# A late group of tokens is routed in seven tile bodies in place of ten, turned through another PSUM bank

## The edit

The rows of the late group q = 1 are transposed into YR, the PSUM bank of the turned y, in body 1 and not into RB in body 2. VectorE modulates them (h2) instead of ScalarE. Each further piece moves to an earlier body. The eight row scatters go two by two behind the y scatters of bodies 5 to 8, where they were one behind each of bodies 8 to 13 and two behind 14; waits that spaced the y scatters of those bodies are dropped. The work on the table of tiles starts in body 6 and not in body 9.

| piece of group q = 1 | engine | body before | body after |
|---|---|---|---|
| normalize | VectorE | 1 | 0 |
| transpose (late_turn) | TensorE | 2 | 1 |
| modulate (late_h2) | ScalarE, then VectorE | 3 | 1 |
| logits | TensorE | 3 | 2 |
| transpose back (late_back) | TensorE | 5 | 2 |
| late_top | VectorE | 4 | 2 |
| late_exp | ScalarE | 5 | 4 |
| late_rows | ScalarE | 6 | 3 |
| late_score, late_best | VectorE | 6 | 4 |
| late_which, late_choice | VectorE | 7 | 5 |
| late_prefix | TensorE | 8 | 5 |
| late_places, all_counts | VectorE | 9 | 6 |
| row scatters | GpSimd | 8 to 14 | 5 to 8 |

```diff
--- before.py
+++ after.py
@@ -1376,7 +1376,7 @@
         gb_all = sb("gb_all", [P, NB, M])
         phase[0] = experts = ExitStack()
         GATE_STEPS = 8
-        LATE_AT = {n: (n - 8,) for n in range(8, 14)} | {14: (6, 7)}
+        LATE_AT = {n: (2 * n - 10, 2 * n - 9) for n in range(5, 9)}
         tile_x = early_x + [sb(f"tile_x{k}", [P, BIG // P, RW]) for k in range(EARLY, SLOTS)]
         place_y = [sb(f"place_y{k}", [P, BIG // P], I32) for k in range(2 * SLOTS)]
         x_hi = [sb(f"x_hi{k}", [P, BIG], F16) for k in range(2)]
@@ -1455,7 +1455,7 @@
 
             def body(n, live):
                 LOAD, _, _, _, _ = live
-                if n == 10:
+                if n == 7:
 
                     sp.wait_ge(S["table_step"], COUNT_STEPS)
                     for expert in range(E):
@@ -1558,12 +1558,6 @@
                     second = n in LATE_AT
                     wait(pool, "y_step", 2 * (i + 1))
                     for s in range(width(i) // P):
-                        if second and s == 1:
-                            wait(pool, "x_hi_done", n + 3)
-                        elif second and s == 2:
-                            wait(pool, "gelu_done", FC * (n + 1) + 2)
-                        elif second and s == 3:
-                            wait(pool, "hid_hi_done", 2 * (n + 1) + 1)
                         pool.indirect_dma_start(
                             out=y_rows, out_offset=bass.IndirectOffsetOnAxis(ap=place_y[i % (2 * SLOTS)][:, s:s + 1], axis=0),
                             in_=y_out[at][:, s, :], in_offset=None, bounds_check=K * NTOK - 1, oob_is_err=False)\
@@ -1571,7 +1565,6 @@
                     if second:
                         pool.wait_ge(S["late_rows"], LATE)
                         pool.wait_ge(S["late_place"], 8)
-                        wait(pool, "hid_hi_done", 2 * (n + 1) + 2)
                         for k in LATE_AT[n]:
                             late_scatter(LG * K + k)
             tiles(body)
@@ -1597,15 +1590,6 @@
                 act.wait_ge(S["late_guess"], 1)
                 nc.scalar.activation(guess_l[:, :], ln_l[:, :], ACT.Exp, scale=-0.5).then_inc(S["late_guess"], 1)
 
-            def late_h2():
-
-                act.wait_ge(S["late_turned"], 1)
-                for k in range(2):
-                    b = NB - 2 + k
-                    nc.scalar.activation(h2_late[:, LATE - 2 + k, :], RB[:, k * T:(k + 1) * T], ACT.Identity,
-                                         scale=mod_t[:, 3, b:b + 1], bias=mod_t[:, 2, b:b + 1])\
-                        .then_inc(S["late_h2"], 1)
-
             def late_exp(q):
 
                 own = slice(q * LG, (q + 1) * LG)
@@ -1616,7 +1600,7 @@
 
                 act.wait_ge(S["late_back"], q + 1)
                 for k in range(2):
-                    turned = (DN, RB)[q][:, k * T:(k + 1) * T].rearrange("p (j t m) -> p j t m", j=1, t=TT)
+                    turned = (DN, YR)[q][:, k * T:(k + 1) * T].rearrange("p (j t m) -> p j t m", j=1, t=TT)
                     nc.scalar.activation(rows_l[:, 2 * q + k, :, :, 0:M], turned.to_broadcast([P, K, TT, M]),
                                          ACT.Copy).then_inc(S["late_rows"], 1)
 
@@ -1629,11 +1613,9 @@
                 _, T1, UPW, _, BACK = live
                 parity, other = n % 2, 1 - n % 2
                 if n == 3:
-                    late_h2()
-                elif n == 5:
+                    late_rows(1)
+                elif n == 4:
                     late_exp(1)
-                elif n == 6:
-                    late_rows(1)
                 elif n == 7:
                     late_tanh()
                 if BACK and n - 3 < NBIG:
@@ -1739,6 +1721,14 @@
                     nc.vector.tensor_scalar(xn_l[:, k, :], x_all[:, TT * (NB - 2) + k, :], mv2[k // TT][:, k % TT, 0:1],
                                             root_l[:, k:k + 1], ALU.subtract, ALU.mult).then_inc(S["late_xn"], 1)
 
+            def late_h2():
+
+                dve.wait_ge(S["late_turned"], 1)
+                for k in range(2):
+                    b = NB - 2 + k
+                    nc.vector.tensor_scalar(h2_late[:, LATE - 2 + k, :], YR[:, k * T:(k + 1) * T], mod_t[:, 3, b:b + 1],
+                                            mod_t[:, 2, b:b + 1], ALU.mult, ALU.add).then_inc(S["late_h2"], 1)
+
             logits = RB[:, 0:LG * E].rearrange("p (g e) -> p g e", e=E)
 
             def late_top(q):
@@ -1919,22 +1909,17 @@
                 parity, other = n % 2, 1 - n % 2
                 if n == 1:
                     late_places(0)
-                elif n == 4:
-                    late_top(1)
-                elif n == 6:
-                    late_score(1)
-                    late_best(1)
-                elif n == 7:
+                elif n == 5:
                     late_which(1)
                     late_choice(1)
-                elif n == 9:
+                elif n == 6:
                     late_places(1)
                     all_counts()
-                elif n == 10:
+                elif n == 7:
                     all_ends()
-                elif n == 11:
+                elif n == 8:
                     all_steps()
-                elif n == 12:
+                elif n == 9:
                     all_experts()
                     all_table()
                 elif n == 13:
@@ -1965,8 +1950,14 @@
                     late_best(0)
                     late_which(0)
                     late_choice(0)
+                    late_normal()
                 elif n == 1:
-                    late_normal()
+                    late_h2()
+                elif n == 2:
+                    late_top(1)
+                elif n == 4:
+                    late_score(1)
+                    late_best(1)
                 if UPW:
                     for k in range(2):
                         pair = slice(k * FC // 2, (k + 1) * FC // 2)
@@ -2030,15 +2021,15 @@
             def late_turn():
 
                 pe.wait_ge(S["late_xn"], 2 * TT)
-                pe.wait_ge(S["late_place"], 1)
                 for k in range(2 * TT):
-                    ins = nc.tensor.transpose(RB[:, k * P:(k + 1) * P], xn_l[:, k, :], ident[:, :])
+                    ins = nc.tensor.transpose(YR[:, k * P:(k + 1) * P], xn_l[:, k, :], ident[:, :])
                 ins.then_inc(S["late_turned"], 1)
 
             def late_logits(q):
 
                 if q == 1:
                     pe.wait_ge(S["late_h2"], 2)
+                    pe.wait_ge(S["late_place"], 1)
                 dst = RB[:, 0:LG * E]
                 both = br_sb[:, :].rearrange("p (o e) -> p o e", o=1).to_broadcast([1, 2, TT * E])
                 nc.tensor.matmul(dst, ones_row[:, :], both, start=True, stop=False)
@@ -2050,17 +2041,14 @@
 
             def late_back(q):
 
-                if q == 1:
-                    pe.wait_ge(S["late_less"], 2)
                 for k in range(2 * TT):
-                    ins = nc.tensor.transpose((DN, RB)[q][:, k * P:(k + 1) * P],
+                    ins = nc.tensor.transpose((DN, YR)[q][:, k * P:(k + 1) * P],
                                               h2_late[:, 2 * q + k // TT, k % TT * P:(k % TT + 1) * P], ident[:, :])
                 ins.then_inc(S["late_back"], 1)
 
             def late_prefix(q):
 
-                if q == 1:
-                    pe.wait_ge(S["late_rows"], LATE)
+                pe.wait_ge(S["late_less"], q + 1)
                 pe.wait_ge(S["late_counts"], 2 * (q + 1))
                 dst = RB[:, 0:LG * E]
                 earlier = (counts[LAST % 2], counts_l[0])[q]
@@ -2110,13 +2098,11 @@
                     fetch(n + 1)
                 if n == 1:
                     late_prefix(0)
+                    late_turn()
                 elif n == 2:
-                    late_turn()
-                elif n == 3:
                     late_logits(1)
+                    late_back(1)
                 elif n == 5:
-                    late_back(1)
-                elif n == 8:
                     late_prefix(1)
                 if n == 2:
                     pe.wait_ge(S["late_rows"], LATE // 2)
@@ -2143,6 +2129,8 @@
                     i = n - 3
                     wait(pe, "y_cols_done", parts_to(i + 1))
                     wait(pe, "y_step", 2 * i)
+                    if n == 3:
+                        pe.wait_ge(S["late_rows"], LATE)
                     for s in range(width(i) // P):
                         ins = nc.tensor.transpose(YR[:, s * M:(s + 1) * M], y_cols[i % 2][:, s * P:(s + 1) * P],
                                                   ident[:, :])
```

## What the kernel has to compute

```python
def moe(inputs, Wr, br, W1, b1, W2, b2):
    scores = softmax(inputs @ Wr + br)
    _, top_idx = top_k(scores, 2)
    mask = one_hot(top_idx, 8).sum(-2)
    weights = softmax(where(mask > 0, scores, -inf))
    hid = gelu(einsum('btc,ecd->bted', inputs, W1) + b1)
    expert_out = einsum('bted,edc->btec', hid, W2) + b2
    return einsum('bte,btec->btc', weights, expert_out)

h = layernorm(x) * (1 + ca) + sa
x = x + ga * attention(h)
h = layernorm(x) * (1 + cb) + sb
x = x + gb * moe(h, ...)
```

## Baseline

| | us |
|---|---|
| median of three runs (1094.2 to 1095.04) | 1094.59 |
| the profiled execution | 1093.83 |
| its span | 1092.0 |
| TensorE busy | 1005.3 (92%) |
| VectorE busy | 896.1 (82%) |
| ScalarE busy | 967.0 (89%) |
| GpSimd busy | 788.0 (72%) |
| scatters of y (y_rows), 142 | 155.2, mean 1093 ns |

### One profiled run, no edit

One profiled execution on the slowest core, in us unless ns is written; L12 is line 12 of the kernel. 1 busy time (PEld: TensorE's weight loads), 2 busy tenths in 40 slices (PEclk: granted clock), 3 DMA queues, 4 the chain that ended last, 5 costly groups with the idle time before them and its releaser, 6 DMA issues. The chain is left out here.

```text
span 1092.0 us, 27394 instructions
## 1 busy us (share of the span) xinstructions
PE 1005.3 (92%) x7294; PEld 781.5 (72%) x7294; DVE 896.1 (82%) x2757; ACT 967.0 (89%) x3517; POOL 788.0 (72%) x1197
## 2 busy tenths in 40 slices
PE   5899999999999999999999999999989999999700
PEld 3478888888888888888888888888865555579600
DVE  5778889988889998888888888888676997778736
ACT  6899999999999999999999999999779999999433
POOL 6665567787877778777777777777736677877743
PEclk9999999999999999999999999999999999999955
DMA  5320000001000000000000000000044333331167
GB/s 154 109 66 14 14 19 23 23 26 35 26 26 23 26 23 14 17 18 13 16 14 16 13 17 16 17 13 16 19 126 121 100 103 109 92 89 38 46 218 252
DMA packets 53849, 57.91 MB, mean 53 GB/s; under 512 B 8108, under 2 KB 42783, under 8 KB 53700
## 3 DMA queue, kind: packets, MB, share of 16 engines
q1 hardware_dynamic: 36612, 35.11, 10.9%
q0 software_dynamic: 8640, 16.87, 4.7%
q10 hardware_dynamic: 8448, 4.20, 1.3%
HBM read 33.08 MB, written 23.97 MB: 52 GB/s over the span
## 5 line engine op out<-in xcount | busy, mean ns | idle before, releaser
L753 ACT ACTIVATE squares<-unit 128x128 f32<-128x128 f32 x1024 | 273.3, 303 | 3.6 <-PE unit L1225 3.3
L565 POOL TENSOR_TENSOR roped<-roped,rope_b 128x512 f32<-128x512 f32 x132 | 175.0, 1326 | 92.3 <-DVE rope_b L1085 89.9
L753 ACT ACTIVATION_READ_ACCUMULATOR squares<-unit 128x1 f32 x1024 | 235.2, 236 | 0.0
L1567 POOL DMA_INDIRECT y_rows<-y_out,place_y x142 | 155.2, 1093 | 52.2 <-issue 40.5
L1085 DVE TENSOR_TENSOR rope_b<-unit,sin_sb 128x512 f32<-128x512 f32 x256 | 174.6, 682 | 14.6 <-ACT squares L753 12.4
L731 ACT ACTIVATE probs<-scores,rr 128x256 f32<-128x256 f32 x256 | 124.3, 486 | 43.2 <-issue 29.5
L1046 DVE SCALAR_TENSOR_TENSOR acc<-pv,den,acc 128x128 f32<-128x128 f32 x448 | 146.2, 341 | 0.3
L1312 PEld LDWEIGHTS unit<-ident_wr,roped 128*128 128x128 f32 x1024 | 117.4, 141 | 32.2 <-ACT k_t L770 11.6
L1312 PE MATMUL unit<-ident_wr,roped 128*128 128x128 f32 x1024 | 134.7, 275 | 2.1 <-POOL roped L565 2.0
L574 POOL TENSOR_TENSOR roped<-roped,rr 128x1024 f32<-128x1024 f32 x64 | 121.5, 1899 | 13.0 <-DVE roped L1120 12.2
L594 POOL DMA_INDIRECT x_rows<-rows,place x108 | 109.1, 1010 | 22.6 <-issue 19.9
(11 more groups left out here) (304 smaller groups left out, 3055.4 us busy)
## 6 DMA issues: line engine op xcount, KB each, us to landing
shared<-y_rows SPq DMA_DIRECT2D x16, 512.0 KB, 5.5
x_all<-in_L_attn_x SPq DMA_DIRECT2D x32, 128.0 KB, 2.2
h_late<-in_L_ffn_W SPq DMA_DIRECT2D x16, 256.0 KB, 3.4
out_x<-hidden ACTq DMA_DIRECT2D x16, 256.0 KB, 2.7
rope_b<-x_rows SPq DMA_DIRECT2D x13, 258.0 KB, 3.0
tile_x<-x_rows SPq DMA_DIRECT2D x12, 258.0 KB, 3.4
y_rows<-y_out,place_y POOLq DMA_INDIRECT x142, 2.5
ga_b<-mod_dram SPq DMA_DIRECT2D x32, 64.0 KB, 2.9
```

Of the source, the lines that this page charges most:

```text
L565: pool.tensor_tensor(out=roped[parity][:, u, heads], in0=roped[parity][:, u, heads], in1=rope_b[:, u % 2, heads], op=ALU.add)\
L753: nc.scalar.activation(squares[:, c * D:(c + 1) * D], UN[0][:, c * D:(c + 1) * D], ACT.Square, accum_out=ssq[parity][:, u * H + c:u * H + ...
L1567: pool.indirect_dma_start(out=y_rows, out_offset=bass.IndirectOffsetOnAxis(ap=place_y[i % (2 * SLOTS)][:, s:s + 1], axis=0), in_=y_out[at] ...
```

## Measured

The edit hardly moved the run time (+0.36%).

The changed kernel took 1099.16 us (median of nine runs, 1096.26 to 1099.79) against 1094.6 us (1094.2 to 1095.08) before: ratio 1.0036, 95% interval 1.0026 to 1.0046. It is slower by 4.6 us, where 1093.4 us was forecast. Its runs also spread over 3.5 us, where those of the kernel before spread over 0.9 us. The profiled execution is the slowest on record, 1100.76 us, so its rows show 7 us more than before and not 4.6.

The account below looks back on a forecast made before the run. The prediction took GpSimd's back-to-back scatters to set the end of the expert stage. From 1094.6 us it took 1.8 for filled gaps and added 0.6 for a later tile 2, giving about 1093.4 us, range 1090.8 to 1095.6.

Parts of the forecast that it names:

- 0.6 us for a late tile 2: Expert stage: y of tile 2 may come later, as VectorE and ScalarE take on late-group work before it; estimated cost 0.6 us.
- so there is room: VectorE, 14.22 of 20 us busy in 830 to 850, can take the late group's modulation, scores and choice before tile 2's y.
- TensorE's own gains: Expert stage: whatever TensorE gains doesn't count, as GpSimd runs behind it; no time in the sum.
- a run of scatters 0.3 us apart: GpSimd from 860.15 us to the last y scatter at 1046.24: no wait for data, so GpSimd sets the end.
- the last wait of ScalarE: Before the mixing stage: ScalarE waits 28.4 us, as mixing can start only after the last y scatter.
- The 1.8 us from the filled gaps: GpSimd before tiles 3 and 4: late row scatters fill gaps of 1.24 and 1.17 us to 0.3, gaining 1.8 us.
- The way to the other side: Bodies 5 and 6: busy VectorE delays TensorE and tile 2's y, and scatters lengthen; 1097.8 us, chance of slower 0.11.
- 2 us of delay: Slower case, at tile 2: y comes 2 us late because VectorE holds up TensorE.
- 3 us for longer scatters: Slower case, on GpSimd: scatters lengthen beside VectorE, 0.1 us more on each of 30.

## Looking back

### Why the prediction was wrong

**The cause.** In two bodies (turns of the loop over the expert tiles) the change makes TensorE wait longer for VectorE: 3.25 us in body 2, where it had waited 2.67, and 3.55 us in body 5, where it had not waited. Behind each wait TensorE runs at 1.2 GHz for 3 to 4 us, its matmuls of 512 columns 0.43 us apart in place of 0.215, which it did not do there before. The result y of every later tile, and behind the last one its scatters and the mixing stage, come later by this. With the two gaps filled with matmuls of no use, so that the clock stayed at 2.4 GHz, the changed kernel took 1095.33 us in place of 1099.16, against 1094.6 before the change. The Trainium skill, "TensorE: Matmul & The Clock Gate", section "Part 1: The HAM clock gate", describes this: the clock goes to half after idleness and comes back after sustained work. The trace agrees, 0.57 granted in the 4 us behind the second gap and 1.00 when it was filled.

**Where the larger gap comes from.** In the kernel before, VectorE chose the experts of the second late group in body 7 and TensorE counted positions in body 8, without a wait. The change puts both into body 5. TensorE runs ahead of VectorE within a body: it was through with the up projection of tile 5 at 842.6 us, while VectorE had still to do hid_lo of tile 4, for which it had waited 2.20 us for ScalarE, and y of tile 1, and only then the choice, whose counts came at 846.0 us. With the count alone moved to the end of body 5 on TensorE the kernel took 1096.38 us, 2.8 us less, and the wait was 0.50 us.

**Where the other comes from.** VectorE now normalizes the late rows in body 0, 1.6 us of work ahead of hid_lo of tile 0, the positions of the first group and x_lo of tile 2; TensorE waits for this x_lo in body 2, before it transposes tile 3. There it had already waited 2.67 us, at full clock behind it. This move alone, made on the kernel before, cost 1.1 us (1095.7 us), with a wait of 4.02 us in the trace. The two parts, 2.8 and 1.1 us, come to 3.9 of the 4.6 us; the rest was not taken apart.

**The step that failed: 0.6 us for a late tile 2.** The forecast let GpSimd's scatters, from those of tile 2 on, set the end, and allowed 0.6 us for y of tile 2 coming later. This term was mis-sized: y of tile 2 came 5.8 us later in the trace, 0.7 of which is that execution's later start. With 5.8 in place of 0.6 the forecast's own sum gives 1098.6 us (1094.6 - 1.8 + 5.8) against 1099.16 measured; that it comes so near is partly luck, as the 5.8 are of a slow execution. The 0.6 was an estimate beside busy shares, VectorE at 14.2 of 20 us, "so there is room". A busy share says nothing of the order of the work: VectorE waited for ScalarE just where TensorE later waited for VectorE. And as TensorE's own gains were held not to count, the forecast has none of its waits, not even the 2.67 us that it already stood. The waits between two engines in one body were the rows to read.

**The path.** The forecast read a run of scatters 0.3 us apart as proof that GpSimd was never short of data from 860 us on. It only shows that GpSimd was behind; the distance must be followed. In the kernel before it fell from 9.7 us at tile 12 to 0.8 us at tile 31, where GpSimd waited for y again, for 0.25 us. What GpSimd had done before tile 31 was off the path there, and what TensorE and VectorE had done was on it. In the changed kernel the distance at tile 31 was 1.2 us and GpSimd never waited behind tile 2, so the two nearly tie: the last y came 6.7 us later and the last scatter 7.0 us. That the forecast named the last wait of ScalarE rightly (28.4 us for the last y rows) did not help: that wait says who came last, not what had set its pace.

**The 1.8 us from the filled gaps.** They were filled as forecast, 0.30 us ahead of tiles 3 and 4 in place of 1.24 and 1.17. But the way from the first scatter of tile 2 to the last of all became longer and not shorter, 199.8 us in place of 198.6, as the 142 scatters in it (134 of y, 8 of late rows) were busy 157.4 us in place of 154.3. The forecast's sum had nothing for longer scatters. With the late scatters moved to bodies 9 to 12 the changed kernel took 1099.06 us, the same; in that trace GpSimd ended 1.3 us further behind y, so the filling may be worth something against that order, but it won nothing against the kernel before.

**The way to the other side.** The forecast had named it, VectorE holding up TensorE and tile 2, with 1097.8 us, and gave slower 0.11. The mechanism was the right one in its first half. It took 2 us of delay where the trace has 5.8, and left out that an idle TensorE pays twice, in the wait and in the clock behind it. Its 3 us for longer scatters are near what the trace shows (3.1 us), but the last scatter came only 0.4 us later than the delay of y alone would have it.

### What to carry to other kernels

When a chain that alternates between engines is packed into fewer loop bodies, list for each hand-over which engine is ahead; a producer and its consumer in the same body is a wait if the consumer's engine runs ahead, and moving the consumer to the end of its body may take most of it away. If the consumer is TensorE, price an idle gap of some 3 us with the matmuls behind it at half clock, here 1.8 us for each gap. An engine that issues without a wait is not the bottleneck until its distance behind its producer has been followed to the end.

### What the runs showed of the hardware

The length of a wait alone doesn't tell whether TensorE's clock falls behind it. At about 806 us all six kernels that were profiled have one wait of 1.50 us, in work that no edit touches. In two executions the matmuls behind it ran at full clock, in the other four at 1.2 GHz for 3 to 6 us (granted 0.50 to 0.68 in 806 to 810 us). Here the kernel before, with the four transposes behind the wait taking 1.09 us, and the changed kernel, with 0.63 us:

```profile
805.72 1.09 PE L2095 MATMUL xt<-ident_wr,rope_b 128*128 128x128 f32 x4 [1.50 <-DVE x_lo L1956]
```

```profile
806.44 0.63 PE L2083 MATMUL xt<-ident_wr,rope_b 128*128 128x128 f32 x4 [1.50 <-DVE x_lo L1941]
```

Behind the gap of 2.67 us in the kernel before the clock stayed full; behind gaps of 3.25, 3.55 and 4.02 us it fell. The changed kernel's nine runs spread over 3.5 us and those of the three experiments that keep one or both of the long gaps over 3.4 to 4.9 us, those with the gaps filled over 2.6 us, the kernel before over 0.9 us (nine runs) and 2.35 us (27 runs). That the clock makes this spread is likely but not shown: one execution of each kernel was profiled.

GpSimd's scatters keep step with VectorE. In the changed kernel, from about 894 to 966 us, four scatters took 6.05 us again and again, which is the period of a body, with durations of 1.36, 0.98, 0.98 and 1.50 us. The two long ones lie beside VectorE's hid_lo, which reads two tensors from SBUF (946.25 and 947.92 us, 1.29 us for each pair), and each ends about 0.25 us behind it:

```profile
946.29 1.50 POOL L1561 DMA_INDIRECT y_rows<-y_out,place_y  x1 [0.30 <-issue]
948.10 1.36 POOL L1561 DMA_INDIRECT y_rows<-y_out,place_y  x1 [0.30 <-issue]
```

```profile
946.25 1.29 DVE L1966 TENSOR_TENSOR hid_lo<-hidden,hid_hi 128x512 f16<-128x512 f32 x2 [1.04 <-ACT hid_hi L1657]
947.92 1.29 DVE L1966 TENSOR_TENSOR hid_lo<-hidden,hid_hi 128x512 f16<-128x512 f32 x2 [0.37 <-ACT hid_hi L1657]
```

The first fence is GpSimd's timeline and the second VectorE's. The Trainium skill, "GPSIMD Engine Reference", section "Specifications", has GpSimd contend for SBUF with VectorE's instructions of two SBUF inputs; these rows agree. So GpSimd's lag stood still in those tiles (about 10.3 us at tiles 7 to 12, 9.7 at 14 to 19) and shrank only in the later ones, where four scatters took about 5.5 us in a body of 6.1 us. That VectorE's instruction is what makes the two scatters long is read from these rows; no run took it away.
